# A transformer layer in hyperbolic space: arctanh by powers on GpSimd, squares off ScalarE, and the last unit as a straight program

### What does this kernel compute?

```python
def logmap0(x):
    n = _norm(x)
    return jnp.arctanh(jnp.clip(n, EPS, MAX_TANH_ARG)) * x / n
def expmap0(v):
    n = _norm(v)
    return jnp.tanh(n) * v / n
def mobius_add(x, y):
    ...
    num = (1 + 2 * xy + y2) * x + (1 - x2) * y
    den = (1 + 2 * xy + x2 * y2).clip(EPS)
    return num / den
def plin(x, w, b):
    return expmap0(logmap0(x) @ w + b)
...
ada = t_emb @ w_ada + b_ada
sh_msa, sc_msa, g_msa, sh_mlp, sc_mlp, g_mlp = jnp.split(ada, 6, axis=-1)
xn = layer_norm(logmap0(x))
xm = expmap0(xn * (1 + sc_msa) + sh_msa)
q = _to_heads(plin(xm, w_q, b_q))          # k and v alike, 16 heads of 16
...
scores = jnp.einsum('bhqd,bhkd->bhqk', qt, kt) / math.sqrt(HD)
attn = jax.nn.softmax(scores, axis=-1)
out_h = expmap0(jnp.einsum('bhqk,bhkd->bhqd', attn, vt))
attn_out = plin(_from_heads(out_h), w_o, b_o)
x = mobius_add(residual, expmap0(g_msa * logmap0(attn_out)))
residual = x
xn = layer_norm(logmap0(x))
xm = expmap0(xn * (1 + sc_mlp) + sh_mlp)
ff = plin(plin(xm, w_f1, b_f1), w_f2, b_f2)
return mobius_add(residual, expmap0(g_mlp * logmap0(ff)))
```

### What does the change do?

Of the first three units and of the second batch, the arctanh goes from VectorE to GpSimd, where roots and reciprocals are powers (`log_scale`). The squared norm it needs of `x1` comes from the numbers of the Möbius sum and not from the row. The squares that ScalarE did in the loop go to VectorE (`u_sq`, `u2_sq`) and to GpSimd (`split` of the second batch). The last unit is a function of its own on VectorE, ScalarE and GpSimd (`last_unit`): wide operations stand between the links of the arctanh, and the last sum is shared by three engines and stored in two parts. The modulation is copied out by ScalarE with GpSimd adding its bias, `x` is loaded in six pieces, `parts` makes its copies with fewer operations, key and query tiles are turned in another order, and the tables of all engines are arranged anew.

```diff
 PE_AT = {
-    HEAD: "ada.0 ada.1 ada.2 ada.3 foldT.0 foldT.1 foldT.2 foldT.3 ada.4 uT.0 za.0 zv.0 zb.0 ada.5 uT.1 foldF.0"
-        " za.1 zv.1 zb.1 uT.2 foldP.0 foldF.1 za.2 zv.2 zb.2 uT.3 foldB.0 za.3",
-    2: "zv.3", 5: "zb.3", 32: "uT.4", 34: "za.4", 36: "zv.4 |", 38: "zb.4 |", 52: "uT.5", 54: "za.5",
-    56: "zv.5 zb.5 |", 70: "y.0 uT.6 y.1", 74: "za.6 |", 77: "zv.6", 78: "zb.6 |", 96: "uT.7", 100: "za.7",
-    102: "zv.7 zb.7", 106: "u2T.0 u2T.1", 108: "ffG.0", 110: "ffG.1 |", 114: "ffF.0", 116: "ffF.1 |", 135: "y.2",
-    139: "y.3", 174: "u2T.2", 177: "u2T.3 ffG.2 ffG.3", 180: "ffF.2 ffF.3 |", 197: "y.4", 201: "y.5",
-    236: "u2T.4 u2T.5", 238: "ffG.4", 240: "ffG.5 ffF.4 ffF.5 |",
-    255: "y.6 y.7 u2T.6 u2T.7 ffG.6 ffG.7 ffF.6 ffF.7",
+    HEAD: "ada.0 ada.1 ada.2 ada.3 uT.0 ada.4 foldT.0 foldT.1 za.0 foldT.2 foldT.3 zv.0 zb.0 foldF.0 uT.1 ada.5"
+        " za.1 zv.1 zb.1 uT.2 foldP.0 foldF.1 foldB.0 za.2 zv.2 zb.2 uT.3",
+    1: "za.3", 6: "zv.3", 9: "zb.3", 22: "uT.4", 23: "za.4", 24: "zv.4 |", 25: "zb.4", 43: "uT.5",
+    47: "za.5 zv.5 zb.5", 64: "uT.6", 67: "za.6", 68: "y.0 y.1 |", 70: "zv.6 |", 74: "zb.6 |", 98: "uT.7",
+    105: "u2T.0 u2T.1", 108: "ffG.0 ffG.1 ffF.0 ffF.1", 109: "za.7", 114: "zv.7", 116: "zb.7 |", 135: "y.2 y.3",
+    176: "u2T.2 | u2T.3 ffG.2 ffG.3 ffF.2", 177: "ffF.3", 197: "y.4", 200: "y.5 |", 238: "u2T.4 |",
+    241: "u2T.5 ffG.4 ffG.5 ffF.4 ffF.5",
+    255: "y.6 y.7 y.8 y.9 u2T.6 u2T.7 ffG.6 ffG.7 ffF.6 ffF.7",
...
 ACT_AT = {
-    HEAD: "foldT.0 foldT.1 foldT.2 foldT.3 u_first.0 uT.0 u_rest.0 split.0 uT.1 foldF.0 split.1 foldP.0 uT.2"
-        " foldF.1 uT.3 split.2 foldB.0",
-    5: "split.3", 33: "u_sq.4", 38: "split.4", 52: "u_sq.5", 56: "split.5", 70: "u_sq.6", 78: "split.6",
-    81: "mid_tanh.0", 101: "u_sq.7", 108: "u2_sq.0 split.7", 132: "end_tanh.0", 152: "mid_tanh.1", 175: "u2_sq.4",
-    195: "end_tanh.1", 214: "mid_tanh.2", 238: "u2_sq.8",
-    255: "end_tanh.2 mid_sq.12 mid_tanh.3 x1.3 u2_sq.12 end_sq.12 end_tanh.3",
+    HEAD: "ada.0 ada.1 u_first.0 ada.2 ada.3 uT.0 ada.4 foldT.0 foldT.1 u_rest.0 foldT.2 foldT.3 split.0"
+        " foldF.0 uT.1 ada.5 split.1 uT.2 foldP.0 foldF.1 foldB.0 uT.3 split.2",
+    9: "split.3", 79: "mid_tanh.0", 128: "end_tanh.0", 147: "mid_tanh.1", 192: "end_tanh.1", 211: "mid_tanh.2",
+    255: "end_tanh.2 last_unit.3",
...
 SP_ORDER = (
-    "qkT.0 qkT.1 qkT.2 qkT.3 qkT.4 qkT.5 qkT.6 qkT.7 qkT.8 qkT.9 qkT.10 qkT.11 qkT.12 qkT.13 qkT.14"
-    " qkT.15 end_tanh.0 end_tanh.1 end_tanh.2 end_tanh.3")
+    "kT.0 qT.0 qT.1 kT.1 qT.2 qT.3 kT.2 kT.3 kT.4 kT.5 qT.4 qT.5 kT.6 qT.6 qT.7 kT.7 qT.8 kT.8 qT.9 kT.9"
+    " kT.10 qT.10 qT.11 kT.11 kT.12 kT.13 qT.12 qT.13 kT.14 kT.15 qT.14 qT.15 end_tanh.0 end_tanh.1"
+    " end_tanh.2 last_unit.3")
...
-ACT_SQUARES = {"mid_sq": (3,), "u2_sq": (0, 1, 2, 3), "end_sq": (3,)}
...
+                if work.power is None:
+                    ts(t_, t_, EPS, ALU.max).then_inc(ab_ready, 1)
+                    return
+                link(ts(t_, t_, EPS, ALU.max))
+                link(tt(t_, t_, minus_one.to_broadcast(t_.shape), ALU.pow))
+                mark(mul(a_, a_, t_))
+                mul(b_, b_, t_).then_inc(ab_ready, 1)
+
+            def log_scale(n2, s, w):
+
+                n, rn, om, op, p, den = (t[:, 0:w] for t in (rowt[4], rowt[1], rowt[5], rowt[6], rowt[7], rowt[8]))
+
+                def power(o, a, by):
+                    return tt(o, a, by.to_broadcast(a.shape), ALU.pow)
+
+                link(ts(n, n2, EPS2, ALU.max))
+                link(power(rn, n, minus_half))
+                link(mul(n, n, rn))
+                link(ts(n, n, MAX_TANH, ALU.min))
+                mark(ts(op, n, 1.0, ALU.add))
+                link(ts(om, n, -1.0, ALU.mult, 1.0, ALU.add))
+                link(power(den, op, minus_one))
+                link(mul(om, om, den))
+                link(power(p, om, sixteenth))
+                link(ts(den, p, 1.0, ALU.add))
+                mark(mul(den, den, den))
+                link(mul(p, p, p))
+                link(mul(den, den, op))
+                for i in range(3):
+                    mark(ts(om, p, 1.0, ALU.add))
+                    if i < 2:
+                        link(mul(p, p, p))
+                    else:
+                        after(work.count)
+                    link(mul(den, den, om))
+                link(power(den, den, minus_one))
+                link(mul(p, n, den))
+                link(mul(p, p, p))
+                link(ts(om, p, 4 * ATANH[-1], ALU.mult, ATANH[-2], ALU.add))
+                for coef in ATANH[-3::-1]:
+                    link(mul(om, om, p))
+                    link(ts(om, om, 4.0, ALU.mult, coef, ALU.add))
+                link(mul(om, om, den))
+                mark(ts(rn, rn, MAX_TANH, ALU.mult, 1.0, ALU.min))
+                link(ts(om, om, 32.0, ALU.mult))
+                return mul(s, om, rn)
...
+            if kind == "x_norm":
+                eng.wait_ge(x_stats_ready, n + 1)
+                eng.wait_ge(rstd_ready, n)
+                mean, var = (stats[:, TB * n:TB * (n + 1), i] for i in range(2))
+                n2 = x_n2[:, TB * n:TB * (n + 1)]
+                link(mul(n2, mean, mean))
+                link(add(n2, n2, var))
+                link(ts(n2, n2, float(D), ALU.mult))
+                log_scale(n2, rowt[3][:, 0:TB], TB).then_inc(x_logs_ready, 1)
+            elif kind == "x1_norm":
+
+                link(mul(sum_n2, sum_n2, n2_1))
+                link(mul(n2_1, t_, t_))
+                link(mul(n2_1, n2_1, sum_n2))
+                log_scale(n2_1, rowt[3][:, 0:UT], UT).then_inc(logs_ready, 1)
+            elif kind in ("x_rstd", "x1_rstd"):
+
+                if kind == "x_rstd":
+                    eng.wait_ge(x_logs_ready, n + 1)
+                else:
+                    eng.wait_ge(logs_ready, n + 1)
+                    eng.wait_ge(stats_ready, n + 1)
...
             for kind, n in JOBS["sp"]:
-                if kind == "qkT":
-
+                if kind in ("kT", "qT"):
                     sp.wait_ge(parts_ready, n // CH + 1)
                     b, cols_ = n // TB, slice(P * (n % TB), P * (n % TB + 1))
-                    sp.dma_start_transpose(kT[:, b, :, cols_], k_rows[:, n % CH]).then_inc(kT_ready[n], 16)
-                    sp.dma_start_transpose(qT[:, b, :, cols_], q_rows[:, n % CH]).then_inc(qT_ready[n], 16)
+                    if kind == "kT":
+                        sp.dma_start_transpose(kT[:, b, :, cols_], k_rows[:, n % CH]).then_inc(kT_ready[n], 16)
+                    else:
+                        sp.dma_start_transpose(qT[:, b, :, cols_], q_rows[:, n % CH]).then_inc(qT_ready[n], 16)
                 elif kind == "end_tanh":
                     sp.wait_ge(out_ready, n + 1)
                     sp.dma_start(out[:, UT * n:UT * (n + 1)], u2).then_inc(stored, 16)
-            sp.wait_ge(stored, 16 * LAYER_UNITS)
+                elif kind == "last_unit":
+                    sp.wait_ge(out_added, 2)
+                    sp.dma_start(out[:, UT * n:UT * n + 2], u2[:, 0:2]).then_inc(stored, 16)
+                    sp.wait_ge(out_ready, n + 1)
+                    sp.dma_start(out[:, UT * n + 2:UT * (n + 1)], u2[:, 2:4]).then_inc(stored, 16)
...
+                elif kind == "last_unit":
+                    for t in range(2):
+                        pool.wait_ge(gx_ready, t + 1)
+                        pool.wait_ge(ax_ready, UT + t + 1)
+                        work.add(u2[:, t], u2[:, t], y_sb[:, t]).then_inc(out_added, 1)
+                elif kind == "ada" and n > 0:
+                    drained(pool, kind, n)
+                    pair = mods[:, n // 3, 2 * (n % 3):2 * (n % 3) + 2].rearrange("p m d -> p (m d)")
+                    work.add(pair, pair, bada_sb[:, 512 * (n % 3):512 * (n % 3 + 1)]).then_inc(mods_ready, 1)
+                elif kind == "split" and n >= TB // CH:
+                    for t in range(CH):
+                        drained(pool, ("zv", "zb")[t], n)
+                        work.mul(sqs[n][:, t], z[:, t], z[:, t]).then_inc(zsq_ready, 1)
...
-                elif kind == "mid_sq" and on_act(kind, n) and n % UT == 0:
-
-                    v = n // UT
+                elif kind == "last_unit":
+
+                    act.wait_ge(stored, 16 * n)
                     for t in range(UT):
-                        drained(act, "y", 2 * v + t // 2)
+                        drained(act, "y", 2 * n + t)
                         square(y_sb[:, t], gz[:, t], s1[:, t:t + 1])
-                    act.wait_ge(gy_ready, 2 * v + 1)
-                    act.wait_ge(stored, 16 * v)
-                    for t in range(UT):
+                        act.wait_ge(gy_ready, 2 * n + t + 1)
                         square(x1[:, t], u2[:, t], s2[:, t:t + 1]).then_inc(ysq_ready, 1)
-                elif kind == "x1" and n == LAYER_UNITS - 1:
-                    act.wait_ge(a_ready, 2 * n + 1)
+                    act.wait_ge(norm_ready, 2 * n + 1)
```

(265 more changed lines are left out.)

146 lines of the change are left out of this document (74 added, 72 removed), and 30 rows, old and new, of tables (DVE_ORDER, POOL_ORDER).

### What does the profiler show before the change?

One profiled execution on the slowest core, in us unless ns is written; L12 is line 12 of the kernel. 1 busy time (PEld: TensorE's weight loads), 2 busy tenths in 40 slices (PEclk: granted clock), 3 DMA queues, 4 the chain that ended last, 5 costly groups with the idle time before them and its releaser, 6 DMA issues.

```text
span 412.8 us, 6404 instructions
## 1 busy us (share of the span) xinstructions
PE 349.4 (85%) x2099; PEld 129.7 (31%) x2099; DVE 316.7 (77%) x1116; ACT 281.8 (68%) x395; POOL 69.4 (17%) x198
## 2 busy tenths in 40 slices
PE   0989996998999999999999999999999999805830
PEld 0356673111313143124422211441311261301520
DVE  4848898895594986999886939766766849489996
ACT  1052314999797977997889899959799959340130
POOL 0021022012101012203305040322121241300000
PEclk9999998999999999999999999999999999965985
DMA  7950424552014050330000600000100000010001
GB/s 284 377 192 2 81 46 78 102 65 39 2 21 83 2 101 1 28 77 2 1 2 0 154 1 2 0 2 1 52 2 0 3 1 2 0 52 0 2 1 51
DMA packets 37489, 19.69 MB, mean 48 GB/s; under 512 B 34512, under 2 KB 34768, under 8 KB 37200
## 3 DMA queue, kind: packets, MB, share of 16 engines
q1 hardware_dynamic: 36448, 16.78, 17.1%
q10 hardware_dynamic: 1008, 2.49, 1.7%
HBM read 8.79 MB, written 2.10 MB: 26 GB/s over the span
## 4 chain that ended last, share of the span: by engine, by line
PE 41%; DVE 21%; ACT 20%; issue 11%; DMA 3%; SPq 1%; POOL 1%; DVEq 0%; POOLq 0%
ACT probs L642 18%; PE sc_ps L692 13%; PE acc_ps L814 10%; PE acc_ps L692 8%; PE sc_ps L798 7%; DVE small L1231 3%; DVE small L1223 3%; DMA qT<-in_w_ada 2%; DVE qT L1231 2%; PE sc_ps L739 2%; DVE lay L1231 1%; DVE proj L1231 1%; DVE proj L1223 1%; PE acc_ps L700 1%; DVE small L1228 1%
## 5 line engine op out<-in xcount | busy, mean ns | idle before, releaser
L642 ACT ACTIVATE probs<-sc_ps 128x1024 f32<-128x1024 f32 x256 | 239.3, 1117 | 32.9 <-PE sc_ps L798 32.4
L814 PE MATMUL acc_ps<-probs,v 128*17 128x512 f32 x1024 | 134.7, 598 | 0.9 <-ACT probs L642 0.8
L798 PE MATMUL sc_ps<-qT,kT 64*128 64x512 f16 x512 | 91.4, 384 | 13.6 <-DMA qT<-parts 2.6
L798 PEld LDWEIGHTS sc_ps<-qT,kT 64*128 64x128 f16 x512 | 22.7, 93 | 140.6 <-ACT probs L642 112.3
L1223 POOL TENSOR_TENSOR small<-small 128x4 f32<-128x4 f32 (+2 forms) x113 | 44.4, 402 | 63.6 <-DVE small L1223 36.1
L1227 POOL TENSOR_SCALAR small<-small 128x4 f32<-128x4 f32 (+3 forms) x40 | 10.3, 257 | 177.2 <-DVE small L853 66.3
L1231 DVE SCALAR_TENSOR_TENSOR small<-small 128x4 f32<-128x4 f32 (+3 forms) x156 | 29.9, 195 | 5.1
L814 PEld LDWEIGHTS acc_ps<-probs,v 128*17 128x17 f32 x1024 | 16.9, 95 | 38.6 <-issue 31.2
L692 PE MATMUL acc_ps<-wqkv_sb,proj 128*128 128x512 f32 (+1 forms) x64 | 24.7, 523 | 0.8 <-ACT proj L607 0.8
L692 PE MATMUL sc_ps<-qT,small 128*128 128x512 f32 x24 | 13.9, 731 | 12.1 <-DMA qT<-in_w_ada 11.1
L707 PE MATMUL sc_ps<-qT,kT 128*128 128x512 f16 x40 | 11.8, 463 | 14.5 <-DVE lay L1231 14.5
(11 more groups left out here) (121 smaller groups left out, 436.3 us busy)
## 6 DMA issues: line engine op xcount, KB each, us to landing
out_x<-lay SPq DMA_DIRECT2D x4, 512.0 KB, 2.6
x_sb<-in_x SPq DMA_DIRECT2D x3, 512.0 KB, 20.6
qT<-in_w_ada SPq DMA_DIRECT2D x3, 512.0 KB, 11.5
attn<-in_w_f SPq DMA_DIRECT2D x1, 1024.0 KB, 17.5
w_sb<-in_w_f SPq DMA_DIRECT2D x1, 1024.0 KB, 19.4
kT<-in_b_ada ACTq DMA_DIRECT2D x1, 768.0 KB, 7.1
wqkv_sb<-in_w_qkv SPq DMA_DIRECT2D x1, 768.0 KB, 15.3
x_sb<-in_x ACTq DMA_DIRECT2D x1, 512.0 KB, 5.0
```

What stands on the lines that cost most here:

```text
L642: act.activation(probs[:, kt % RING, 2 * (n % 2):2 * (n % 2) + 2], sc_ps[:, SLOT[n]], ACT.Exp, scale=1.0 / math.sqrt(HD)).then_inc(probs_r ...
L798: mm = pe.matmul(sc_ps[:, SLOT[n], j], kT[rows, b, 2 * hg + n % 2, P * kt:P * (kt + 1)], qT[rows, b, 2 * hg + n % 2, QW * qh:QW * (qh + 1) ...
L814: mm = pe.matmul(acc_ps[32 * j:32 * j + HD + 1, g % 2], v1[:, TB * b + kt, HG * hg + j], probs[:, n % RING, j], start=(kt == 0), stop=(kt ...
```

### What were the times without the change?

| | us |
|---|---|
| measured, median of three | 413.83 |
| the profiled execution, its own time | 414.6 |
| its span | 412.8 |
| TensorE busy | 349.4 |
| VectorE busy | 316.7 |
| ScalarE busy | 281.8 |
| GpSimd busy | 69.4 |
| first exponential starts | 67.28 |
| last exponential ends | 354.88 |

### What was predicted before the run?

The loop was taken as largest, 287.60 us with TensorE busy 274.11 and ScalarE 253.98. Gains in loop, ahead and behind were subtracted: 413.8 - 7.5 - 2.8 - 2.5 = 401.0 us, range 394 to 409 us.

### Faster or slower?

The kernel now needs 3.2% more time.

The changed kernel took 427.92 us (median of four, 425.84 to 428.33) against 413.99 us for the kernel before: a ratio of 1.032, with a 95% interval of 1.0293 to 1.0348. The spans of the two profiled executions are 426.0 and 412.8 us, so the traces hold 13.2 us of the difference.

The account below looks back on a forecast made before the run.

Parts of the forecast that it names:

- GpSimd at 59.89 us has room for slow powers, and the tables give them twenty exponentials or more: In the loop: GpSimd, busy 59.89 us, can take the slow powers, with twenty exponentials or more of time; no cost counted.
- 7 to 8 us from ScalarE's squares: In the loop: taking the squares off ScalarE leaves it about 234 us of work and gains 7 to 8 us.
- The strongest rival, 416 us: In the loop: VectorE stalls four times, 3 to 4 us each, for GpSimd's squares; about 416 us; chance of slower 0.07.
- Ahead of the loop: Before the first scores: two transposes in place of four, 1.34 us each, and fewer parts operations; 2.5 to 3 us gained.
- Behind the loop: Last stage, 57.90 us: wide operations in waits of links, about 2 us; shared last sum and half store, 1 us; counted 2.5.

### Why was the prediction wrong?

The forecast was 401 us (394 to 409), a gain in each of three stages. The kernel took 427.9 us. The main cause is the arctanh on GpSimd, a slow chain of small operations that holds up TensorE and, behind it, ScalarE. With all products at their former places and the squares on ScalarE, the kernel takes 417.3 us with the arctanh on VectorE and 432.1 us with it on GpSimd; the loops are 291.1 and 306.1 us. Taken in steps: from the kernel before, at 414.0 us, the new first stage, last unit and smaller `parts` lead to 417.3 us; the arctanh on GpSimd then leads to 432.1; the new tables, drawn up around it, and the moved squares win 4.1 us back, to 427.9.

The steps depend on their order: within the new tables the kernel is slower with the arctanh on VectorE (439.5 us). Nor do the 15.0 us, as large as what the change added to the loop (287.6 to 302.6 us), lie at the same places in both kernels. At the former places each of the three units loses about 5 us; in the changed kernel the first loses 6.7 us and the others 1.6 and 1.9, and of the rest 4.0 us are lost before exponential 96.

**"GpSimd at 59.89 us has room for slow powers, and the tables give them twenty exponentials or more."** This is the step that failed. It read the share of busy time of an engine as if the work were free of a deadline, and put the length of the chain at nothing. The arctanh with the root behind it is a chain: its some forty small operations took from 171.5 to 188.9 us in the first unit, 17.4 us, five powers of more than a microsecond among them, and behind it stand u2, its transposes and four products. The arctanh alone took 15.4 us; on VectorE, in the kernel of 417.3 us, it took 5.5. From ScalarE's tanh, at 164.2 us, to the transposes the changed kernel needed 25.8 us, and TensorE reached their place 22.4 us after the tanh.

TensorE has one fixed order, so when u2 is late, the scores behind it are late too and ScalarE runs dry. In the changed kernel TensorE stood still 3.40 us for u2 of the first unit. The 3.40 us are about half of what was lost there: exponentials 88 to 120 took 47.1 us in place of 40.4. Most of the other half is the clock. TensorE came back from its wait at 1.2 GHz and not 2.4 (eight transposes of 1.94 us, 1.09 before): the granted clock was 0.50 from 188.5 to 195.3 us, 5.3 us of it behind the wait, and half of that, 2.7 us, is an estimate of its cost. At the other two units, whose transposes stand two exponentials later in the new table, TensorE waited 0.33 us at most.

The Trainium skill, "TensorE: Matmul & The Clock Gate", What's actually happening, has these two levels, with the lower one for an idle array; by that rule, the trace agrees. On GpSimd's own pace, the Trainium skill, "GPSIMD Engine Reference", Engine selection, puts elementwise work with two inputs on VectorE and calls GpSimd about 2 times slower. The trace agrees for the product of 128x256 (0.92 us on GpSimd, 0.42 on VectorE) and is milder for a wide one (1.52 us for 128x768 on GpSimd; VectorE took 1.23 us for 128x1024, so by an estimate about 0.92 for 768). What hurts here is the length of the chain of small operations.

**The arctanh of the second batch** was late in the same way. In the changed kernel it stands in GpSimd's queue between the values of chunks 1 and 2, from 56.1 to 74.7 us; VectorE, done with its own part of chunk 2 at 72.7, waited for chunk 2's values until 76.2, and of the 3.4 us won before the first exponential nothing was left at the sixteenth. With these two jobs exchanged that stall went (4.6 us), and chunk 4 was late instead: 434.3 us in all. Most of the stall doesn't last: at exponential 64 the changed kernel stands 0.1 us behind that of before, and the two kernels with the former places, which have no such stall, 0.6 and 1.0 us ahead of it.

**"7 to 8 us from ScalarE's squares."** Nothing. With all squares put back on ScalarE the changed kernel took 427.5 us, and ScalarE waited 42.5 us for scores in place of 58.4. The squares stood beside the products, where TensorE gives no scores, and ScalarE had that time free. The 7 to 8 us were a share of the 13.5 us in which TensorE has no instruction, but no gain stood behind them. The work left to ScalarE was mis-sized too: about 234 us is less than the 239.3 us of the exponentials alone, as the rows of the squares overlap with the work beside them; ScalarE's busy time fell to 240.6 us. In the kernel before, the same move alone is harmful: 430.2 us. At the one chunk that was read, TensorE waited 2.16 us for a bank that VectorE, which works in order, freed only behind its new squares; whether that is all of it isn't shown.

**The strongest rival, 416 us, was on the right side for the wrong reason.** It held that VectorE would stand still for GpSimd's squares of 128x768. In the changed kernel it waited for them twice in the loop, 1.4 us in all, and with them back on ScalarE the kernel took 429.3 us, no less than the change. The rival named neither the arctanh nor u2.

**Ahead of the loop** 2.8 us were forecast and 3.4 measured: the first exponential starts at 63.9 us in place of 67.3, and on the queue two transposes fewer stand ahead of it, as forecast. What was missed is that it isn't kept. With the arctanh on VectorE and the former places, 2.4 us are won at the first exponential, 0.1 is left at exponential 32 and 1.2 at 96; TensorE waits 1.48 and 2.33 us for transposed keys at exponentials 23 and 25.

**Behind the loop** 2.5 us of gain were forecast and 1.7 us lost. The chain of waits of the changed kernel, last stage:

```profile
373.93 2.61 DMA out_x<-lay
376.56 3.31 ACT lay L705 x16
...
392.27 7.50 PE sc_ps L818 x24
399.77 0.89 PE sc_ps L811 x8
```

The squares of the last unit now wait for the store of the unit before (2.61 us), for their scratch is the stored tile; before, four of the eight ran ahead of that store. And the centrings, put into the waits of the arctanh, are done at its end, at 392.1 us. TensorE starts its filler products, whose results nobody uses and which only keep it busy, only then: 24 of them, 7.5 us, while u2 is ready from 397.5. Before, 30 fillers began at 376.5 and ended with u2. With 8 in place of 24 the changed kernel took 424.9 us, 3.0 less. The gain that was forecast is there, 2.1 and 0.6 us: from the last of those squares to u2 it is 17.6 us in place of 19.7, and from the transposes to the end 26.4 in place of 27.0. What the sum had at nothing is the wait for the store, 2.1 us more from the last exponential to the end of the squares, and the fillers, which hold the transposes back 2.1 us behind u2, where before they began 0.3 us ahead of the end of u2.

What stays open: why the loop with the former places and the arctanh on VectorE is still 3.5 us longer than before was followed only to the two waits for keys; why the tables' other changes, with the arctanh back on VectorE in them, cost more than with it on GpSimd (439.5 against 427.9 us) was seen only at its first stall, chunk 4, and not followed to the end; and the harm of the squares' move in the kernel before was read at one chunk.

### What carries over to other kernels?

A free engine is only a gain for work that nobody waits for: ask of each chain of small operations how long it takes there from first to last (here 15.4 us in place of 5.5), and which place in the in-order engine's table stands behind it. Work of an engine that waits for scores anyway can be free where it stands; before moving it, look at what that engine does in the same stretch and not at its total. Where one term is moved and the order tables are arranged anew at once, put the old tables and the new term together in one kernel, as that shows what the term costs apart from them.

### What did the runs show of the hardware?

- A power on GpSimd took 1.04 to 1.18 us for 128x4 numbers in the arctanh and 1.67 us for 128x8, where its multiplications of 128x4 take 0.2 us. Five of them are 5.4 of the 17.4 us of arctanh and root.
- A wait of 3.40 us on TensorE left the granted clock at 0.50 for 6.8 us in the changed kernel; waits of 3.57 to 3.76 us, with the former places, for 3.4 us each. At that clock eight products take 1.91 us that take 1.05 at full clock. By the estimate of half the time at that clock behind the wait, this is 2.7 us in the one and 1.7 us in the other.
- Filler products that begin too late cost more than a low clock: with 16 fewer, the last stage was 2.0 us shorter at a granted clock of 0.67 in place of 0.73.
